# Last 32 items of layer 1 as dense matrices: single weights added in device memory, then multiplied in by matmul

**Profile.** How to read it: one execution, slowest core, us unless ns; L and a number is a source line. 1 busy time by engine, 2 the same in 40 slices (tenths; PEclk the granted TensorE clock), 3 DMA queues, 4 the chain that set the end, 5 groups by cost and what they waited for, 6 DMA issues and landing times.

```text
span 1782.9 us, 26639 instructions
## 1 busy us (share of the span) xinstructions
PE 1409.0 (79%) x6792; PEld 1150.3 (65%) x6792; DVE 1054.2 (59%) x4273; ACT 731.3 (41%) x2109; POOL 1074.0 (60%) x864
## 2 busy tenths in 40 slices
PE   4678888888888869986887888788676754879998
PEld 3566676676776647875766666666565643547886
DVE  5566877878888756555445445544544434565235
ACT  4455566476674642423322322332222221663212
POOL 1677777777777501888888888888888881000000
PEclk9788778788787779998999999899988876999999
DMA  6544444444444301666666666666666668030000
GB/s 197 169 121 122 120 119 125 118 130 124 120 123 120 92 1 13 71 71 71 72 71 71 72 72 71 72 72 69 72 71 71 72 71 244 5 120 15 15 15 28
DMA packets 127272, 154.62 MB, mean 87 GB/s; under 512 B 22392, under 2 KB 110330, under 8 KB 127130
## 3 DMA queue, kind: packets, MB, share of 16 engines
q0 software_dynamic: 80192, 111.01, 39.0%
q1 hardware_dynamic: 43732, 38.76, 6.9%
q10 hardware_dynamic: 3206, 3.20, 0.5%
HBM read 79.73 MB, written 73.18 MB: 86 GB/s over the span
## 4 chain that ended last, share of the span: by engine, by line
PE 35%; issue 30%; DVE 14%; DMA 9%; POOL 4%; ACT 3%; DVEq 2%; POOLq 0%; ACTq 0%; SPq 0%
PE PS L1042 9%; DMA sum<-R,rowid 7%; PE PS L1241 5%; PE PS L1254 5%; DVE R L1550 5%; PE PS L1156 3%; POOL sum L591 3%; PE PS L1144 2%; PE PS L1056 2%; DMA ht<-htab,gat 2%; DVE ht L1671 2%; PE PS L997 2%; POOL ht L575 1%; PE PS L1088 1%; PE PS L1070 1%
## 5 line engine op out<-in xcount | busy, mean ns | idle before, releaser
L591 POOL DMA_INDIRECT sum<-R,rowid x416 | 646.9, 1555 | 219.4 <-issue 110.7
L575 POOL DMA_INDIRECT ht<-htab,gat x416 | 415.6, 999 | 138.9 <-issue 110.7
L1144 PE MATMUL PS<-XN,R 128*128 x832 | 243.6, 444 | 165.1 <-ACT R L806 165.1
L816 ACT ACTIVATE R<-PS 128x512 f32<-128x512 f32 x208 | 124.2, 597 | 516.8 <-DMA sum<-R,rowid 481.5
L1042 PE MATMUL PS<-ht,R 128*128 128x260 f32 x832 | 289.4, 508 | 53.9 <-DVE ht L1671 53.3
L1144 PEld LDWEIGHTS PS<-XN,R 128*128 128x128 f32 x832 | 172.4, 216 | 220.8 <-issue 194.5
L1699 DVE TENSOR_TENSOR xc<-PS,key 128x512 f32<-128x512 f32 x104 | 71.9, 692 | 340.9 <-PE PS L1088 340.9
L1042 PEld LDWEIGHTS PS<-ht,R 128*128 128x128 f32 x832 | 201.0, 254 | 110.9 <-DVE ht L1671 71.5
L735 ACT ACTIVATE ht<-ht 128x64 f32<-128x64 f32 x832 | 209.9, 334 | 3.4
L1550 DVE TENSOR_TENSOR R<-PS,R 128x260 f32 x416 | 177.7, 427 | 36.3 <-PE PS L1042 21.9
L997 PEld LDWEIGHTS PS<-qn,R 128*128 128x128 f32 x832 | 125.1, 221 | 17.6 <-issue 9.3
(11 more groups left out here) (302 smaller groups left out, 1953.2 us busy)
## 6 DMA issues: line engine op xcount, KB each, us to landing
sum<-zero SPq DMA_DIRECT2D x26, 384.0 KB
ht<-htab,gat POOLq DMA_INDIRECT x416
sum<-R,rowid POOLq DMA_INDIRECT x416, 3.8
R<-sum SPq DMA_DIRECT2D x9, 640.0 KB, 9.7
R<-in_L_ffn_W_dram SPq DMA_DIRECT2D x2, 2048.0 KB, 11.1
ht<-sum SPq DMA_DIRECT2D x6, 640.0 KB, 9.7
htab<-R SPq DMA_DIRECT2D x4, 650.0 KB, 3.6
X<-in_x_dram ACTq DMA_DIRECT2D x4, 640.0 KB, 10.7
```

The source lines that it names most:

```text
L575: pool.indirect_dma_start(G[j][:, u, :], None, htab, bass.IndirectOffsetOnAxis(ap=gat[j][:, u:u + 1], axis=0)).then_inc(gathered[j], 16)
L591: pool.indirect_dma_start(sum1, bass.IndirectOffsetOnAxis(ap=rowid[b % RING][:, u:u + 1], axis=0), M[b % 2][:, u, :], None, compute_op=ALU ...
L816: act.activation(M[h][:, u:u + 2, :], PS[:, 4 + u // 2, :].rearrange("p (u c) -> p u c", u=2), ACT.Copy).then_inc(s["sums_kept"], 1)
L1144: mm = pe.matmul(sum_slot(u), node_src[h][:, u, :], XN[:, ds(t[u], 1), :], start=True, stop=True)
```

**Starting point.**

| what | value |
|---|---|
| median of 3 executions | 1786.47 us (1783.54 to 1789.31) |
| the profiled execution, time / span | 1784.61 / 1782.9 us |
| mean granted TensorE clock | 0.877 |
| busy: PE / DVE / ACT / POOL | 1409.0 / 1054.2 / 731.3 / 1074.0 us |
| layer 0 in the window 300 to 450 us, busy: PE / DVE / POOL | 126.6 / 125.5 / 112.5 us of 150 |
| layer 1 in the window 900 to 1100 us, busy: PE / DVE / POOL | 161.6 / 101.0 / 167.0 us of 200 |

**Computes.**

```python
msgs = edge_vals[:, None] * x[edge_col]            # x: normalized output of the FFN
agg = jax.ops.segment_sum(msgs, edge_row, num_segments=n)
h = (1.0 + eps[0]) * x + agg
h = _bn_relu(h @ W1 + b1, g1, be1)
h = _bn_relu(h @ W2 + b2, g2, be2)
```

**Patch.** Items 384 to 415 leave layer 1. For each of them layer 0 computes, on VectorE, a key (position in the tile times 3200 plus src) and the total weight of equal keys. After the gathers, GpSimd adds these weights one by one to two zeroed matrices in device memory, each scatter with 128 single words, in two streams of 16. The matrices are loaded back in seven blocks, and in 25 late batches TensorE multiplies them with the features of the two largest tiles; VectorE joins that with the node's own part. The FFN's chunks move to other batches, and the first three tiles are normalized ahead of the first batch. The layouts of some buffers change with it.

```diff
-PHASE = 20
+DENSE = 32
+STREAMS = 2
+STREAM = DENSE // STREAMS
+BLOCKS = 3
+DENSE_AT = 5
+LATER_BATCHES = NBATCH - DENSE // BATCH
+LATER_ITEMS = ITEMS - DENSE
+FFN_AT = (0, 12, 32, 52, 72)
+SOURCE_AT = FFN_AT[-1] - 1
+WIDE = 4
...
+        adj = [nc.dram_tensor(f"adj{j}", [(j + 1) * 13 * P, D], F32).ap() for j in range(STREAMS)]
...
+        def dense_item(b):
+            q = (b - DENSE_AT) // 2
+            return q if b >= DENSE_AT and (b - DENSE_AT) % 2 == 0 and q < DENSE else None
...
         def hid_groups(c, at):
             if c == 1:
-                return range(*((0, 0), (0, 0), (0, 0), (0, 3), (3, 6), (6, 9), (9, 12), (12, 16))[at])
-            return range(2 * at, 2 * at + 2)
+                return range(4 * (at - 3), 4 * (at - 2)) if 3 <= at < 7 else ()
+            return range(2 * at, 2 * at + 2) if c < NC and at < MH else ()
...
SyncE:
+            for j in range(STREAMS):
+                for half in range(j + 1):
+                    sp.dma_start(adj[j].rearrange("(p r) c -> p r c", p=P)[:, half * 13:(half + 1) * 13, :],
+                                 zero[:, :, :].to_broadcast([P, 13, D])).then_inc(s["zeroed"], 16)
             for part in range(ZERO_PARTS):
...
+            for u in range(STREAMS):
+                sp.wait_ge(dense_added[u], 16 * STREAM)
+            sp.wait_ge(s["f_scaled"], 1)
...
+            for j in range(-(-NT // WIDE)):
+                lo, hi = j * WIDE * P, min((j + 1) * WIDE * P, NPAD)
+                if j >= 2:
+                    sp.wait_ge(s["dense_done"], (j - 1) * WIDE)
+                for u in range(STREAMS):
+                    sp.dma_start(ADJ[j % 2][:, u:2 * u + 1, 0:hi - lo], blocks[u][:, :, lo:hi]).then_inc(block_in[j % NC], 16)
+            sp.wait_ge(s["dense_done"], NT)
...
GpSimd:
-            pool.wait_ge(s["zeroed"], 16 * ZERO_PARTS)
-            for b in range(NBATCH):
+            pool.wait_ge(s["zeroed"], 16 * (ZERO_PARTS + BLOCKS))
+            pool.wait_ge(s["dense_ready"], 1)
+            cells = [a.rearrange("r (c o) -> (r c) o", o=1) for a in adj]
+            for r in range(STREAM):
+                for j in range(STREAMS):
+                    q = DENSE - 1 - j * STREAM - r
+                    if r:
+                        pool.wait_ge(dense_added[j], 16 * r)
+                    hold()
+                    pool.indirect_dma_start(cells[j], bass.IndirectOffsetOnAxis(ap=pair_row[:, q:q + 1], axis=0),
+                                            pair_sum[:, q:q + 1], None, compute_op=ALU.add).then_inc(dense_added[j], 16)
+
+            for b in range(LATER_BATCHES):
...
ScalarE:
-            f_norm(0, (TC - 1,), 1)
+            f_norm(0, (TC - 1, TC - 2, TC - 3), 1)
...
TensorE, layer 0:
+                    if q is not None and u < 2:
+                        pe.matmul(PS[:, 4 + u, 3 * P:4 * P], (pair_key, pair_w)[u][:, q:q + 1].to_broadcast([P, P]), ident[:, :],
+                                  start=True, stop=True)
...
TensorE, layer 1:
+            def source_sums(n):
...
+                for k, t in enumerate((largest, largest, second)):
+                    mm = pe.matmul(PS[:, 6 + n % 2, 0:D], ADJ[j % 2][:, k, n % WIDE * P:(n % WIDE + 1) * P], XN[:, ds(t, 1), :],
+                                   start=(k == 0), stop=(k == BLOCKS - 1))
+                mm.then_inc(s["dense_done"], 1)
...
+                if 0 <= b - SOURCE_AT < NT:
+                    source_sums(b - SOURCE_AT)
...
                 if b == 0:
-                    pe.wait_ge(s["f_norm"], 1)
+                    pe.wait_ge(s["f_norm"], 3)
...
VectorE, layer 0:
+            def pair_totals(q, b):
+                v.wait_ge(s["tile_summed"], b * BATCH + 2)
+                step(v.tensor_copy(pair_same[:, 0, :], PS[:, 5, 3 * P:4 * P]))
+                step(v.scalar_tensor_tensor(out=pair_same[:, 1, :], in0=PS[:, 4, 3 * P:4 * P], scalar=pair_key[:, q:q + 1],
+                                            in1=lower[:, :], op0=ALU.is_equal, op1=ALU.mult, accum_out=pair_first[:, q:q + 1]))
+                step.wait()
+                step(v.scalar_tensor_tensor(out=pair_same[:, 1, :], in0=PS[:, 4, 3 * P:4 * P], scalar=pair_key[:, q:q + 1],
+                                            in1=pair_same[:, 0, :], op0=ALU.is_equal, op1=ALU.mult,
+                                            accum_out=pair_sum[:, q:q + 1]))
...
+                if b and dense_item(b - 1) is not None:
+                    pair_totals(dense_item(b - 1), b - 1)
+                if b == DENSE_AT - 2:
+                    pair_keys()
+                if b == DENSE_AT + 2 * DENSE:
+                    pair_rows()
                 v.wait_ge(s["ex_out"], b + 1)
...
VectorE, layer 1:
-            f_tile(0, TC - 1)
-            f_scales(TC - 1, TC, 1)
-            f_tile(0, TC - 2)
+            for u in range(3):
+                f_tile(0, TC - 1 - u)
+            f_scales(TC - 3, TC, 3)
...
+            def keep_source(n):
+                v.wait_ge(s["dense_done"], n + 1)
+                v.scalar_tensor_tensor(out=SELF[:, n:n + 1, :], in0=XN[:, n:n + 1, :], scalar=small[:, 3:4],
+                                       in1=PS[:, 6 + n % 2:7 + n % 2, 0:D], op0=ALU.mult, op1=ALU.add).then_inc(s["dense_kept"], 1)
...
-                v.scalar_tensor_tensor(out=xc[:, :, :], in0=XN[:, c * TC:(c + 1) * TC, :], scalar=small[:, 3:4], in1=z,
-                                       op0=ALU.mult, op1=ALU.add).then_inc(s["xc_ready"], 1)
+                v.tensor_tensor(xc[:, :, :], SELF[:, c * TC:(c + 1) * TC, :], z, ALU.add).then_inc(s["xc_ready"], 1)
```

More of the change, by code:

```diff
@@ L88 @@
 assert HEADROOM < CAP
-assert PHASE * BATCH * NT <= ITEMS * TC and PHASE % RING == 0 and (NC - 1) * PHASE < NBATCH
+assert all((DENSE + at * BATCH) * NT <= ITEMS * c * TC for c, at in enumerate(FFN_AT) if c) and DENSE * NT <= ITEMS * STREAMS
+assert SOURCE_AT + NT <= LATER_BATCHES and DENSE_AT + 2 * DENSE < NBATCH - RING
 FREE = 1
@@ L150, in build @@
         A = R2[:, :].rearrange("p (t c) -> p t c", t=NT)
-        H1 = R1[:, 0:KD * NPAD].rearrange("p (k n) -> p k n", k=KD)
+        H1 = R1[:, 0:KD * NPAD].rearrange("p (i k n) -> p i k n", i=NC, k=KD)
+        SELF = R1[:, 0:NT * D].rearrange("p (t c) -> p t c", t=NT)
+        ADJ = [R2[:, j * BLOCKS * WIDE * P:(j + 1) * BLOCKS * WIDE * P].rearrange("p (k c) -> p k c", k=BLOCKS) for j in range(2)]
         H2 = R3[:, 0:KD * NPAD].rearrange("p (k n) -> p k n", k=KD)
@@ L274, in build @@
         earlier = part(BATCH * P).rearrange("p (u e) -> p u e", u=BATCH)
+        pair_key, pair_w, in_tile_of, pair_at, pair_first, pair_sum = (part(DENSE) for _ in range(6))
+        pair_row = part(DENSE).bitcast(I32)
+        pair_same = part(2 * P).rearrange("p (j e) -> p j e", j=2)
+        pair_spare = part(STREAMS)
         each = (TABLES - 1) * TC * D
@@ L344, in posts_left, with x_landed, sums_landed, phase @@
             return [(NC - 1, at) for at in range((NBATCH - safe_after(hi)) * 2, 8 + 3 * (hi - lo))]
+        def x_landed(c):
+            return 32 if c == NC - 1 else 16
+        def sums_landed(c):
+            return x_landed(c) + 16 * (STREAMS * len(range(c, -(-NT // WIDE), NC)) + TABLES)
+        def dense_item(b):
+            q = (b - DENSE_AT) // 2
+            return q if b >= DENSE_AT and (b - DENSE_AT) % 2 == 0 and q < DENSE else None
+        def phase(b):
+            c = next((c for c in range(1, NC) if b < FFN_AT[c]), NC)
+            return c, b - FFN_AT[c - 1]
         def hid_groups(c, at):
             if c == 1:
-                return range(*((0, 0), (0, 0), (0, 0), (0, 3), (3, 6), (6, 9), (9, 12), (12, 16))[at])
-            return range(2 * at, 2 * at + 2)
+                return range(4 * (at - 3), 4 * (at - 2)) if 3 <= at < 7 else ()
+            return range(2 * at, 2 * at + 2) if c < NC and at < MH else ()
+        def out_parts(c, at):
+            if c == 1:
+                return range(*{7: (0, 3), 8: (3, 6), 9: (6, 8), 10: (8, 10)}.get(at, (0, 0)))
+            return (at - MH,) if c < NC and MH <= at < MH + 2 * TC else ()
+        def out_tiles(c, at):
+            if c == 1:
+                return range(*{8: (0, 1), 9: (1, 3), 10: (3, 4), 11: (4, 5)}.get(at, (0, 0)))
+            return ((at - MH - 2) // 2,) if c < NC and MH + 1 < at < MH + 2 * TC + 2 and at % 2 == 0 else ()
+        def closes(c, at):
+            return c < NC and at == (11 if c == 1 else MH + 2 * TC)
         names = """idx_clear dst_in src_in watt_in vec_in f0w_in gw_in r1_in zero_set zeroed ones_set ident_set
@@ L368, in build @@
         s = {n: sem(n) for n in names}
-        x_in = [sem(f"x_in{c}") for c in range(NC)]
+        block_in = [sem(f"block_in{c}") for c in range(NC)]
         gathered = [sem(f"gathered{j}") for j in range(RING)]
-        sums_in = [sem(f"sums_in{c}") for c in range(NC)]
+        dense_added = [sem(f"dense_added{j}") for j in range(STREAMS)]
         added = [sem(f"added{u}") for u in range(TABLES)]
@@ L465, in _ @@
```

(140 more changed lines are left out.)

10 lines of the change are left out of this document (5 added, 5 removed).

**Predicted.** GpSimd's scatters were taken to pace steady layer 1, and layer 0 to be a balanced loop. Terms -60 + 5 + 24 + 10 + 3 = -18 us gave 1769 us, range 1747 to 1797; chances faster 0.68, same 0.13, slower 0.19.

**Outcome.** The kernel now needs 1.4% less time.

The changed kernel takes 1761.78 us, median of 4 (1759.97 to 1764.10), against 1786.08 us of the kernel before (1783.54 to 1789.31): ratio 0.9862, 95% interval 0.9846 to 0.9878, so 24.3 us faster, 1.4%. The profiled execution has a span of 1762.4 us, 20.5 us less than the profiled one before; the rest is spread between executions.

The account below looks back on a forecast made before the run.

Parts of the forecast that it names:

- 60 us off for the 32: Steady layer 1: GpSimd sets the pace at 1.87 us per scatter, so taking out 32 items removes 60 us.
- The 32 scatters of single weights into the matrices: Between the layers, where GpSimd idles 89 us: they need 60 to 75 us, nearly hidden, costing 5 us.
- The totals of equal keys in layer 0: Layer 0, ahead of the product TensorE waits for: 37 us more VectorE work, 24 us of it on the path.
- the flat share: Layer 0: of the 37 us of added VectorE work, 24 us put on the path; VectorE about 17% idle there.
- the way the forecast could fail: Layer 0 takes all 37 us plus about 20 for matmuls, matrix scatters overrun by 15: near 1797 us; slower: chance 0.19.
- the row of the gathers: Layer 0: gathers take 1.29 us each, read as nearly all issue, in a loop called balanced.
- The start of layer 1: Three normalized tiles before the first sum, and first FFN chunk in 12 batches, not 20, TensorE pacing several: 6 + 4 us.
- Zeroing the matrices: 5 MB more zeroing at the start, together with 5 MB of matrix loads: 3 us.
- The matmuls on the matrices: Source matmuls in late batches of layer 1, where TensorE has room: no cost.

**Why the prediction was right.**

Forecast were 1769 us, 18 us faster, from -60 + 5 + 24 + 10 + 3; measured were 24.3 us. The direction and the mechanism hold, but every term of what the change gives back was mis-sized, two too large and three too small, so it is partly luck that the sum came out near.

**The main cause.** The kernel is faster because GpSimd paces most of layer 1, where it adds the rows of each item to three tables in device memory, and now has 32 items fewer to add. An item takes 1.87 us, of which 1555 ns are the scatter and 0.3 us issue, and the forecast took 60 us off for the 32. With the last eight batches, 32 items, left out of the kernel before, and nothing else, the time falls by 61.8 us (1725.55 us, ratio 0.9657, interval 0.9626 to 0.9687), 59.8 us of it between the first and the last table scatter. That gain is real; the rest of the outcome is what the change gives back.

**The 32 scatters of single weights into the matrices, forecast 5 us: nothing.** They run from 637.0 to 713.3 us, 76 us, in GpSimd's hole between the layers, and GpSimd then still waits 13.2 us for its first table scatter. From layer 0's last product (VectorE's scaling of the gathered rows, once per batch) to the first table scatter it takes 73.2 us with them, and 73.8 us in a kernel that leaves the 32 items and all work on the matrices out.

**The totals of equal keys in layer 0, forecast 24 us of 37 us of vector work: about 16 us.** Without the three VectorE operations and two matmuls per item the kernel takes 1745.93 us, 15.9 us less than with them; by the traces layer 0 gets 13.9 us shorter. The step that failed is the flat share: the prediction put two thirds of the work on the path, as if VectorE's room were equally small in all of layer 0. The work is also smaller: VectorE's busy time grew by 27 us, 10 and 17 us in two stretches, as the operations of an item overlap in the trace. In batches 6 to 27, where VectorE was busy for 72% of the time before, the 10 us cost little (111.3 us from product to product, against 107.0 to 111.9 us in the profiled kernels without the totals). In batches 27 to 69, where it was busy for 82%, the 17 us cost 11 to 13 us (231.6 us, against 218.4 to 220.7). That the busy share is the reason is read from these rows; no run varied it alone.

The two matmuls, put at 20 us in the way the forecast could fail, cost nothing clear of the spread: with them and without the VectorE operations the kernel takes 1744.93 us. That way was also added up wrongly: with 37 and 20 us for layer 0 and 15 us for the matrix scatters its own terms give about 1811 us, not 1797. And the row of the gathers, 1.29 us each, was misread as nearly all issue: 984 ns of it is the instruction's own time. No term of the sum rests on that.

**The start of layer 1, forecast 6 + 4 us: 5 + 11 us.** Three tiles instead of one are normalized before layer 1's first sum; from layer 0's last product to the first table scatter it takes 4.8 us longer than before, about what was put. The squeeze of the first FFN chunk from 20 batches into 12 was under-sized: the first 60 table scatters take 124.1 us instead of 113.2. With all 416 items and only the FFN's chunks moved, they take 120.3 us and the kernel is 8.9 us slower (ratio 1.0055, interval 1.0039 to 1.0072). A batch with four FFN groups holds TensorE for 7.8 us, one with three output parts for 9.1 us, and GpSimd needs 7.5 us.

**Zeroing the matrices, forecast 3 us with their loads: about 5 us, at the start.** VectorE waits 10.6 us for the first gather's rows instead of 6.5, beside 5 MB of zeroing, and the first product starts 5.4 us later. In the window 60 to 85 us the core's 16 DMA engines are busy for a share of 1.03, where it was 0.57 before. The zeroing was started by SyncE and the gather by GpSimd. The Trainium skill, "DMA: Bandwidth & Descriptors", section "Issuing engines are not separate DMA queues", says that transfers started by different engines end up on the same 16 DMA engines and interleave. The trace agrees: with the zeroing moved to later batches the wait falls to 6.55 us and the busy share to 0.57. In those batches the transfers cost 8 us, and the kernel took 1767.91 us, so nothing was gained.

**The matmuls on the matrices, forecast nothing: about 2 us.** They run beside the last hundred table scatters, which take 187.3 us with them and 185.3 us in the kernel that leaves the items and all work on the matrices out; the loads of the matrices are in this difference too. After the last table scatter nothing shows: 306.7 us to the end with them, 307.5 us without, 304.4 us before.

With these sizes the sum is -61.8 + 0 + 16 + 16 + 5 + 2 = -23 us, near the measured 24.3. Layer 0 and the matrix scatters were put 8 and 5 us too high, the start of layer 1, the zeroing and the late matmuls 6, 2 and 2 us too low; these errors partly cancelled. The single terms are good to a few us: a kernel with zeroing, loads and matmuls but without the totals is only 1.5 us slower than one without any of them (1745.93 and 1744.39 us).

What stays open is 4 us of the first batches. They lie in the first 20 table scatters (43.6 us; 39.8 us with the squeeze alone, 38.5 us before), and the same waits stand in the kernel without any work on the matrices. The three tiles finished ahead or the other items that now come first may make them.

**What to carry to other kernels.**

Work taken off the engine that sets the pace is worth its full price only where the other engines have room: 32 items brought 61.8 us at the end of layer 1, and 18.8 us less at its start, where three tiles were normalized ahead and TensorE then had the same FFN work in fewer batches. Room for added work on a second engine is to be read stage by stage: here VectorE's extra work cost little in the stage in which it was busy for 72% of the time, and most of itself in the one with 82%. A hole in the pacing engine's timeline is a good place for new work on it, and this one hid 76 us.

**What the runs showed of the hardware.**

GpSimd's time for an accumulating indirect DMA did not depend on the size of the rows: its median was 1553 ns with 128 words of 4 bytes and 1553 ns with 128 rows of 1 KB.

Two more short matmuls per item came with a higher granted clock and no more time. The clock stood at one of its two levels, 1.2 or 2.4 GHz, at any time; in batches 27 to 69 its mean was 0.80 of the upper level without the matmuls and 0.88 with them, and TensorE's busy time was 186.56 and 182.14 us although it ran 81 matmuls more. Over the whole span the mean was 0.878 to 0.886 in the four executions without them and 0.889 to 0.896 in the four with them, on another chip. Why was not tested.
